# A new engine order, a bank for each PSUM result and shared copies in a two-layer transformer

### What is the reference?

```python
t = _to_tokens(x)
t = t + _L2_attn_ref(_ln_t(t), ...)
t = t + _L2_ffn_ref(_ln_t(t), ...)
t = t + _L3_attn_ref(_ln_t(t), ...)
t = t + _L3_ffn_ref(_ln_t(t), ...)
...
# attention of L3: 6 heads of 16
scores = jnp.einsum('bhqd,bhkd->bhqk', q, k) * scale
scores = jnp.where(causal[None, None], scores, jnp.float32(-jnp.inf))
weights = jax.nn.softmax(scores, axis=-1)
out = jnp.einsum('bhqk,bhkd->bhqd', weights, v)
...
# experts of both: 4 experts, hidden width 384, all computed, top 2 weighted
h = jax.nn.gelu(jnp.einsum('bsd,edh->ebsh', x, w1) + b1[:, None, None, :], approximate=False)
y = jnp.einsum('ebsh,ehd->ebsd', h, w2) + b2[:, None, None, :]
out = jnp.einsum('bse,ebsd->bsd', masked, y)
```

### Which lines change?

All four engines get a new order that is written out unit by unit, where a loop over the layers stood. Each PSUM result has a bank of its own in a table by unit, and the waits that guard a bank now stand in the written order. Work of the second layer's image 0 stands among the expert work of the first layer's image 1, and expert work of the second layer's image 0 among the attention of image 1. The products of zeros within the transformer go from 36 to 11, beside the 11 ahead of its first turn. Copies out of PSUM (turned tokens, values, heads, turned output, parts of the expert input) are done by ScalarE or VectorE according to the unit. The row maximum is one float32r number where it was two, so one VectorE instruction for each unit goes. ScalarE changes its table between Gelu and Exp more often. The cut shows the middle of the new orders (TensorE, ScalarE, VectorE in this order); the functions that they call are those of before, with the bank looked up in a table.

```diff
-PARTS = 2
+PARTS = 1
...
-    X, Y, CHAIN, Z, HIDDEN, RES = 0, 2, 4, 6, (6, 7, 2, 3), (1, 5)
-    PRE_BANK, EXP_BANK = (CHAIN, RES[1], CHAIN, RES[1]), (RES[1], CHAIN, RES[1], CHAIN)
-    PAIR_BANK = ((X, X + 1, Y), (Z, Z + 1, RES[1]), (X, CHAIN, X), (Z, Z + 1, RES[1]))
+    FIRST_TURN = (7, 0, 0, 0)
+    SECOND_TURN = (1, 1, 7, 5)
+    ROWS = (2, 6, 7, 0)
+    CHAIN = (3, 4, 1, 3)
+    PAIR = ((1, 3, 5), (4, 4, 6), (7, 1, 6), (6, 3, 7))
+    SCORES = ((2, 5, 0), (0, 6, 0), (5, 0, 2), (1, 5, 2))
+    WEIGHTS = ((4, 2, 4), (1, 6, 0), (3, 1, 5), (2, 5, 0))
+    HIDDEN = ((0, 3, 2, 7, 5, 1, 5, 2, 4, 6, 0, 7),
+              (7, 0, 2, 4, 6, 4, 3, 5, 2, 7, 7, 4),
+              (4, 1, 0, 6, 1, 4, 0, 1, 2, 5, 4, 2),
+              (2, 6, 0, 1, 4, 3, 5, 1, 7, 6, 3, 2))
+    RES = ((0, 3, 6, 5), (2, 3, 6, 0), (7, 6, 3, 7), (4, 5, 1, 4))
...
+            def hidden_of_high(n, step):
                 l, u = lu(n)
                 f = m.layers[l]
...
+                pe.wait_ge(s_xh[u], l + 1)
+                for i, w in enumerate((f.w1_high, f.w1_low)):
+                    nc.tensor.matmul(hidden_slot(n, step), w[:, P * step:P * (step + 1)], xh[:, u, :], start=(i == 0), stop=False)
+
+            def hidden_of_low(n, step):
+                l, u = lu(n)
+                pe.wait_ge(s_xl[u], l + 1)
+                nc.tensor.matmul(hidden_slot(n, step), m.layers[l].w1_high[:, P * step:P * (step + 1)], xl[:, u, :],
+                                 start=False, stop=True).then_inc(s_F[u], 1)
+
+            def hidden(n, step):
+                hidden_of_high(n, step)
+                hidden_of_low(n, step)
...
-                if e >= 2:
-                    pe.wait_ge(s_ac[u], E * l + e - 1)
...
+            pe.wait_ge(s_ac[0], 3)
+            hidden(1, 4)
+            result(1, 0)
+            turn(2, 0)
+            pe.wait_ge(s_h[1], 4)
+            hidden(1, 5)
+            hidden(1, 6)
+            pair(2, 0)
+            pair(2, 1)
+            pair(2, 2)
+            hidden(1, 7)
+            pe.wait_ge(s_ac[1], 1)
+            hidden(1, 8)
+            pe.wait_ge(s_h[1], 7)
+            result(1, 1)
+            pe.wait_ge(s_h[1], 8)
+            scores(2, 0)
+            hidden(1, 9)
+            scores(2, 1)
+            pe.wait_ge(s_ac[1], 2)
+            pe.wait_ge(s_h[1], 9)
+            scores(2, 2)
+            pe.wait_ge(s_h[1], 10)
+            hidden(1, 10)
+            hidden(1, 11)
+            pe.wait_ge(s_mx[0], 4)
+            result(1, 2)
+            pe.wait_ge(s_h[1], 11)
+            turn_maxima(2)
+            result(1, 3)
+            transposed_scores(2, 0)
+            transposed_scores(2, 1)
+            pe.wait_ge(s_ac[1], 4)
+            values(2)
+            transposed_scores(2, 2)
+            weighted_values(2, 0)
+            turn(3, 0)
+            weighted_values(2, 1)
+            pair(3, 0)
+            turn_heads(2)
+            pair(3, 1)
+            turn_out(2)
+            pair(3, 2)
+            project(2)
+            values(3)
+            keep_warm(nc, m, 2, 6)
+            scores(3, 0)
+            turn(2, 1)
+            scores(3, 1)
+            hidden_of_high(2, 0)
+            pe.wait_ge(s_mx[1], 4)
+            scores(3, 2)
+            hidden_of_low(2, 0)
+            hidden(2, 1)
+            hidden(2, 2)
+            pe.wait_ge(s_mx[1], 5)
+            hidden(2, 3)
+            pe.wait_ge(s_h[0], 14)
+            hidden(2, 4)
+            pe.wait_ge(s_h[0], 15)
+            turn_maxima(3)
+            gate_products(2)
+            hidden(2, 5)
+            transposed_scores(3, 0)
+            transposed_scores(3, 1)
+            transposed_scores(3, 2)
+            result(2, 0)
+            weighted_values(3, 0)
+            weighted_values(3, 1)
...
+            gelu(1, 4)
+            keep_attention(2)
+            gelu(1, 5)
+            gelu(1, 6)
+            high_part(2, 0)
+            high_part(2, 1)
+            high_part(2, 2)
+            keep_turned(2)
+            gelu(1, 7)
+            gelu(1, 8)
+            act.wait_ge(s_Y[1], 2)
+            gelu(1, 9)
+            gelu(1, 10)
+            gelu(1, 11)
+            rows(2, 0)
+            rows(2, 1)
+            nc.scalar.preload_act_table(ACT.Exp)
+            exponential(2, 0)
+            exponential(2, 1)
+            exponential(2, 2)
+            keep_attention(3)
+            keep_heads(2)
+            high_part(3, 0)
+            high_part(3, 1)
+            high_part(3, 2)
+            keep_values(3)
+            nc.scalar.preload_act_table(ACT.Gelu)
+            keep_high(2)
+            gelu(2, 0)
+            gelu(2, 1)
+            gelu(2, 2)
+            gelu(2, 3)
+            gelu(2, 4)
+            rows(3, 0)
+            rows(3, 1)
+            nc.scalar.preload_act_table(ACT.Exp)
+            exponential(3, 0)
+            exponential(3, 1)
+            exponential(3, 2)
+            keep_heads(3)
+            nc.scalar.preload_act_table(ACT.Gelu)
+            gelu(2, 5)
...
-                link(nc.vector.tensor_copy(parts[:, :, :, 0:H], wide))
-                nc.vector.tensor_tensor(parts[:, :, :, H:2 * H], wide, parts[:, :, :, 0:H], ALU.subtract).then_inc(s_mp[u], 1)
+                nc.vector.tensor_copy(parts, wide).then_inc(s_mp[u], 1)
...
+            add_expert(1, 0)
+            stack_pair(2, 0)
+            stack_pair(2, 1)
+            stack_pair(2, 2)
+            add_expert(1, 1)
+            maximum(2, 0)
+            maximum(2, 1)
+            maximum(2, 2)
+            maxima_parts(2)
+            dve.wait_ge(s_ac[1], 2)
+            add_bias(1)
+            dve.wait_ge(s_ba[1], 1)
+            add_expert(1, 2)
+            rows(2, 0)
+            rows(2, 1)
+            add_expert(1, 3)
+            moments(3, 0)
+            keep_values(2)
+            apply_norm(3, 0)
+            low_attention(3)
+            keep_turned(3)
+            out_normed(2)
+            stack_pair(3, 0)
+            keep_out(2)
+            stack_pair(3, 1)
+            add_attention(2)
+            moments(2, 1)
+            stack_pair(3, 2)
+            apply_norm(2, 1)
+            maximum(3, 0)
+            keep_low(2)
+            maximum(3, 1)
+            maximum(3, 2)
+            maxima_parts(3)
+            keep_whole(2)
+            rows(3, 0)
+            gate_scores(2)
+            rows(3, 1)
+            ranks(2)
+            gates(2)
+            add_expert(2, 0)
+            out_normed(3)
+            dve.wait_ge(s_ac[0], 5)
+            add_bias(2)
+            add_attention(3)
+            moments(3, 1)
+            apply_norm(3, 1)
+            dve.wait_ge(s_ba[0], 2)
+            add_expert(2, 1)
```

More of the change, by code:

```diff
@@ L804, in transformer @@
         term = sb("bias_term", [P, U, TPI, C])
-        hid = sb("hidden", [P, 2, HC, N])
+        hid = sb("hidden", [P, HIDS, HC, N])
         vp, mxp, oT, xTF = m.values, m.maxima, m.outT, m.xTF
@@ L904, in gpsimd, with turn @@
             deviations(1, 0)
[L905 to L916, removed]
+            deviations(0, 1)
+            gate_exponential(0)
+            deviations(1, 1)
+            biases(0)
+            deviations(2, 0)
+            gate_exponential(1)
+            biases(1)
+            deviations(3, 0)
+            deviations(2, 1)
+            gate_exponential(2)
+            biases(2)
+            deviations(3, 1)
+            gate_exponential(3)
+            biases(3)
         def tensor(pe):
-            def turn(n, experts, bank):
+            def turn(n, experts):
                 l, u = lu(n)
@@ L960, in scores @@
                 l, u = lu(n)
[L961 to L966, removed]
                 units, width = score_units(l, k)
                 pe.wait_ge(s_st[u], PAIRS * l + 1 + max(h for t, h in units) // 2)
-                view = slot(score_bank(n, k), len(units), width)
+                view = slot(SCORES[n][k], len(units), width)
                 for c, (t, h) in enumerate(units):
@@ L1099, in tensor @@
             keep_warm(nc, m, 2, WARM[5])
[L1100 to L1105, removed]
-            values(0)
[L1107 to L1112, removed]
+            turn(0, 0)
+            keep_warm(nc, m, 0, 2)
@@ new lines, in tensor @@
+            keep_warm(nc, m, 2, 2)
+            turn_maxima(0)
+            scores(1, 0)
+            transposed_scores(0, 0)
+            transposed_scores(0, 1)
+            scores(1, 1)
+            pe.wait_ge(s_ex[0], 1)
+            transposed_scores(0, 2)
+            pe.wait_ge(s_mx[1], 1)
+            scores(1, 2)
+            weighted_values(0, 0)
+            weighted_values(0, 1)
+            turn_maxima(1)
+            turn_heads(0)
+            values(1)
+            transposed_scores(1, 0)
@@ new lines, in tensor @@
+            turn_out(0)
+            transposed_scores(1, 1)
+            project(0)
+            pe.wait_ge(s_ex[1], 1)
+            transposed_scores(1, 2)
+            weighted_values(1, 0)
+            weighted_values(1, 1)
+            turn(0, 1)
```

(235 more changed lines are left out.)

399 lines of the change are left out of this document (102 added, 297 removed).

### What does the profiler show before the change?

How to read it: one execution, slowest core, us unless ns; L and a number is a source line. 1 busy time by engine, 2 the same in 40 slices (tenths; PEclk the granted TensorE clock), 3 DMA queues, 4 the chain that set the end, 5 groups by cost and what they waited for, 6 DMA issues and landing times.

```text
span 147.1 us, 3495 instructions; the slowest of 8 cores (143.5 to 147.1 us)
## 1 busy us (share of the span) xinstructions
PE 135.0 (92%) x1410; PEld 99.2 (67%) x1410; DVE 95.3 (65%) x290; ACT 72.1 (49%) x151; POOL 50.2 (34%) x79
## 2 busy tenths in 40 slices
PE   6599997989767999999999999999899999999992
PEld 2144346856754488456569999996664657999991
DVE  6455947847984779994365768558878426776522
ACT  3016125236924184566765516393592666552630
POOL 8469932028000500000014677802000020487660
PEclk9999999999999999999999999999999999999998
DMA  2999998940000000000000000000000000000100
GB/s 75 257 265 320 129 149 113 260 158 0 4 4 4 4 2 0 0 0 4 0 2 4 0 0 7 0 0 0 0 4 0 0 0 4 0 0 0 31 2 27
DMA packets 2516, 6.74 MB, mean 46 GB/s; under 512 B 1090, under 2 KB 1314, under 8 KB 2372
## 3 DMA queue, kind: packets, MB, share of 16 engines
q1 hardware_dynamic: 2388, 6.37, 19.7%
q10 hardware_dynamic: 112, 0.15, 0.3%
HBM read 6.33 MB, written 0.20 MB: 44 GB/s over the span
## 4 chain that ended last, share of the span: by engine, by line
PE 70%; DVE 15%; ACT 4%; issue 4%; DMA 3%; POOL 2%; DVEq 0%
PE ps L1090 13%; PE ps L1080 12%; PE ps L365 6%; PE ps L199 5%; DVE tr_max L1394 4%; PE ps L670 4%; PE ps L941 3%; DMA x<-in_x 3%; PE ps L1006 3%; PE ps L1026 2%; PE ps L1010 2%; ACT tr_high L1239 2%; DVE tr_stack L1386 2%; PE ps L973 2%; PE ps L355 1%
## 5 line engine op out<-in xcount | busy, mean ns | idle before, releaser
L1287 ACT ACTIVATE tr_hidden<-ps,in 128x256 f32<-128x256 f32 x48 | 19.1, 476 | 18.0 <-PE ps L1080 18.0
L199 PE MATMUL ps<-zeros 128*128 128x512 bf16 x71 | 22.3, 429 | 1.6 <-DVE zeros L474 1.2
L881 POOL TENSOR_SCALAR tr_var<-tr_mv 128x2 f32<-128x2 f32 x8 | 1.9, 232 | 62.9 <-DVE tr_mv L1359 62.9
L1090 PE MATMUL ps<-in,tr_hidden 128*128 128x96 f32 x192 | 23.2, 273 | 0.0
L1090 PEld LDWEIGHTS ps<-in,tr_hidden 128*128 128x128 f32 x192 | 22.5, 192 | 0.0
L1261 ACT ACTIVATE tr_pT<-ps 128x1024 f32<-128x1024 f32 (+2 forms) x12 | 10.9, 917 | 7.9 <-PE ps L1010 7.9
L1080 PE MATMUL ps<-tr_x_high,w_high 96*128 96x256 f32 x48 | 14.6, 305 | 0.0
L1080 PE MATMUL ps<-tr_x_low,w_high 96*128 96x256 f32 x48 | 13.7, 286 | 0.0
L1394 DVE TENSOR_REDUCE tr_max<-ps 128x4 f32<-128x1024 f32 (+2 forms) x12 | 12.6, 1081 | 1.5 <-PE ps L977 1.3
L1080 PE MATMUL ps<-tr_x_high,w_low 96*128 96x256 f32 x48 | 13.5, 281 | 0.0
L365 PE MATMUL ps<-ca_xn,ca_taps 96*96 96x450 f32 (+5 forms) x36 | 13.1, 515 | 0.0
(11 more groups left out here) (204 smaller groups left out, 269.1 us busy)
## 6 DMA issues: line engine op xcount, KB each, us to landing
in<-in_in SPq DMA_DIRECT2D x2, 774.0 KB, 13.6
windows<-in_windows SPq DMA_DIRECT2D x8, 168.0 KB, 12.2
w<-in_w SPq DMA_DIRECT2D x2, 576.0 KB, 11.5
in<-in_in SPq DMA_DIRECT2D x2, 327.8 KB
ca_taps_spread<-in_taps_k SPq DMA_DIRECT2D x1, 324.0 KB, 5.4
ca_taps_spread<-in_taps_v SPq DMA_DIRECT2D x1, 324.0 KB, 6.2
const<-in_const SPq DMA_DIRECT2D x1, 305.0 KB, 7.0
x<-in_x SPq DMA_DIRECT2D x1, 192.0 KB, 4.5
```

What stands on the lines that cost most here:

```text
L199: nc.tensor.matmul(m.ps[:, bank, :], m.zeros[:, 0:P], m.zeros[:, :], start=True, stop=True)
L1090: ins = nc.tensor.matmul(ps[:, RES[e % 2], C * t:C * (t + 1)], hid[:, e % 2, c, P * t:P * (t + 1)], m.layers[l].w2[:, HC * e + c, :], star ...
L1287: nc.scalar.activation(hid[:, e % 2, c, :], hidden_slot(step), ACT.Gelu, bias=m.layers[l].b1[:, step:step + 1]).then_inc(s_h[u], 1)
```

### How long did it take before?

| | before |
|---|---|
| median of 3 runs | 148.65 us (147.43 to 148.78) |
| profiled execution, its own time | 148.88 us |
| its span, slowest core (core 3) | 147.1 us |
| spans of the 8 cores | 143.5 to 147.1 us |
| busy: PE, DVE, ACT, POOL | 135.0, 95.3, 72.1, 50.2 us |
| chain that ended last: PE, DVE, ACT | 70%, 15%, 4% |
| granted TensorE clock, mean of each core | 0.997 to 1.000 |

### Did it help?

Run time went down by 2.8%.

| | before | after |
|---|---|---|
| median in the same comparison | 148.52 us (147.43 to 148.78) | 143.63 us (143.11 to 144.51) |
| ratio | | 0.9718, 95% interval 0.9669 to 0.9768 |
| profiled execution, its own time | 148.88 us | 144.51 us |
| its span, slowest core (core 3) | 147.1 us | 142.7 us |
| busy PE, PEld, DVE, ACT, POOL | 135.0, 99.2, 95.3, 72.1, 50.2 us | 130.3, 97.7, 95.0, 75.7, 50.0 us |

What follows compares the result with a forecast made beforehand. The prediction took TensorE to set the transformer's time, with gains only in the second layer's attention. Its terms, 5.0 + 1.5 + 0.2 - 1.5 = 5.2 us less, gave 143.4 us, with a range of 139.5 to 147.5.

Steps and rivals of the forecast that it cites:

- TensorE bounds the experts, and only the second layer's attention can win: Transformer: TensorE is busy without a break in both expert stretches, so gains can lie only in the second layer's attention.
- The hole at the layer boundary closes: Between the layers: scoring image 0 before image 1's last two expert results nearly closes a 7.5 us hole, about 5 us.
- Hidden products in the place of zeros: Second layer's attention: image 0's hidden products stand where many warming products were, 1.5 us of 4.3 us counted.
- The shorter row maximum: Row maximum: one part less shortens a chain by some 0.2 us.
- VectorE's three maxima delay the other image's additions: Layer boundary: three maxima between image 1's expert additions delay its last addition, and its attention heads the end; 1.5 us lost.
- The rival built on it: Image 1's layer 1, started 3 us later and run serially, ends the kernel near 150.5 us; slower by over 1%: 0.11.

### Why was the prediction right, and which of its terms were not?

The forecast was 143.4 us, 5.2 us less than before; measured were 143.63 us, 4.9 us less (ratio 0.9718, 0.9669 to 0.9768). **The main cause is the new order of the second layer, 3.2 of the transformer's 4.6 us:** scores of image 0 stand among image 1's last expert results, and expert products of image 0 among image 1's attention. With the first undone alone the time from the first transformer turn to the last result went from 89.1 to 93.0 us (92.8 us with a table load moved out of the way), with the second undone alone to 92.6 us (91.8 us with two costs removed), with both undone to 95.4 us at best, where the kernel before had 93.7 us. Giving the copies back to their old engines cost 0.8 us, the row maximum in two parts 0.4 us. TensorE's own time says the same: in the second layer it has 12 products of zeros fewer (18 before, 6 after), at 0.23 us each about 2.8 us, and waits 0.5 us where it waited 1.2 us. That makes about 3.5 us by this estimate, against 3.2 us measured.

- *TensorE bounds the experts, and only the second layer's attention can win.* Right for the experts; the first layer's attention won too (last point). In the changed kernel TensorE is busy for 25.98 of 25.98 us from the first hidden product to the last expert result of the first layer. The Trainium skill, "Perfetto Trace Analysis", section "Optimization Strategy", says that where a kernel has regimes with different most-contended engines, interleaving them may help; this trace agrees, with 3.2 us won in the second layer. The Trainium skill, on the same page, section "Identifying the Most-Contended Engine", takes matmul busy share for a poor measure of how near TensorE is to its peak and the share of weight loads for a better one; the trace agrees in direction only: while the kernel got 2.8% faster, PE went from 92% to 91%, as products of zeros count in it, and the weight loads from 67% to 68%.
- *The hole at the layer boundary closes, 5.0 us.* The mechanism was right: a chain of 7.5 us over the other engines became none. The size was not: undoing it cost 3.7 us with the table load out of the way, and the kernel before could not give 5.0 us there. The step that failed is that only some 2 us of scores were counted as useful in the hole. TensorE's time in these 7.5 us before the change, whole and then for the products of zeros alone (busy us and count of PE first), shows it:

```profile
98.31:105.83 7.52, 6.94 (x51) 4.62 (x50) 5.99 (x17) 3.56 (x8) 0.94 (x2) 1.00 0.00 0
...
98.31:105.83 7.52, 2.05 (x8) 0.78 (x8) 1.00 0.00 0
```

  Zeros took 2.05 us and TensorE waited 0.58 us, so at most 2.6 us of the stretch were to be won. The other 4.9 us were useful: besides the scores image 1's last expert result (1.50 us), products for the values, and image 1's turn and first pair products.
- *Hidden products in the place of zeros, 1.5 us.* Right in kind; undoing it cost 2.7 us, of which some 0.7 us, by estimate, belong to image 0's gate, which had moved along. The zeros were no cost by themselves: with 15 of them taken out of the first layer's attention of the old kernel and the clock still full, that stretch took 25.7 us against 25.5 us on the same core; the clock fell to half in other stretches and on other cores, and that kernel took 6% longer as a whole. So the gain is in filling those waits, not in fewer products of zeros.
- *The shorter row maximum, 0.2 us.* It was 0.4 us, most of it (0.3 us) in the first layer.
- *VectorE's three maxima delay the other image's additions, minus 1.5 us.* This did not show: TensorE had no wait up to the last result of that layer, the maxima ran under expert products, and image 1's first turn followed that result by 3.4 us (104.26 us), against 3.3 us before (103.34 us). The rival built on it, image 1's attention started late and run as one serial chain to an end at 150.5 us, fell with it.
- *What was missing.* The first layer's attention went from 25.6 to 24.2 us, a gain of 1.4 us that the prediction had no term for (the shorter maximum made 0.3 us of it). There TensorE has 13 products of zeros fewer but waits longer, 1.5 us against 0.5 us. Whether the new order or the new banks brought it, the runs don't part. So that the total came out so near is in part luck: 5.2 us were forecast, all for the second layer, and 3.2 us came there; nothing for the first, and 1.4 us came.

### What carries over to other kernels?

Where one engine alternates between a dense stage and a stage of short dependent steps, and there are two independent inputs, put the dense stage of one into the waits of the other; filler that keeps the clock up shows where those waits are, and is to be replaced, not just removed. A part undone in an order that was built around it can cost more than it had brought: here two parts cost 3.7 and 2.7 us to undo, where both together had brought 3.2 us. What a hole can give is read from the trace before, as zeros and waits: in a hole of 7.5 us it was 2.6 us. When a piece is taken off a chain, look for the next longest way first: a table load of 1.28 us on the chain was worth 0.2 us. And look at what moves along: a copy put behind other work took image 0's gate with it, for some 0.7 us.

### What did the hardware show that was not expected?

TensorE lost its clock without a long wait. In the kernel before without its products of zeros, core 7 had no wait longer than 0.70 us between 53 and 60 us, and was granted 0.50 of the clock (1.2 GHz) from 60 us until about 80 us; on core 1 the first layer's attention ran at 1.00 to its end, and the clock fell to 0.50 in the second (108 to 124 us). The timeline of core 7's TensorE shows those waits in brackets, and the products getting longer behind them (0.50 us for four scores at 58.36 us, 0.80 us at 60.22 us):

```profile
57.25 0.41 PE L987 MATMUL ps<-ident_r,maxima 128*128 128x128 f32 x2 [0.49 <-DVE maxima L1405]
58.36 0.50 PE L973 MATMUL ps<-tr_stack 64*128 64x256 f32 x4 [0.70 <-DVE tr_stack L1386]
...
60.22 0.80 PE L973 MATMUL ps<-tr_stack 64*128 64x256 f32 x4
```
